# Second layer of a two-layer network: expert stage moved between two halves of the attention's units, its rows weighted ahead of the scatter

### Which function is being tuned?

```python
def _L1_attn_ref(in_features, W_q, W_k, W_v, W_o):      # 8 x 512 x 128
    Q, K, V = _apply_rope(proj(W_q)), _apply_rope(proj(W_k)), proj(W_v)
    scores = jnp.einsum('bhnd,bhmd->bhnm', Q, K) / jnp.sqrt(jnp.float32(D_K))
    scores = jnp.where(causal[None, None], scores, -jnp.inf)
    attn = jax.nn.softmax(scores, axis=-1)
    head = jnp.einsum('bhnm,bhmd->bhnd', attn, V)
    ...
    return jnp.einsum('bsi,oi->bso', head, W_o)

def _L1_ffn_ref(x, expert_sel, keys, values):
    sel = jax.nn.sigmoid(xf @ expert_sel.T)
    sel_val, sel_idx = jax.lax.top_k(sel, N_HEADS)      # 4 of 64
    gates = gates.at[jnp.arange(N)[:, None], sel_idx].set(sel_val)
    h = jnp.einsum('nd,kde->nke', xf, keys)
    scores = jax.nn.relu(h) * gates[:, :, None]
    out = jnp.einsum('nke,kev->nv', scores, values)
...
    x = x + s * g                                       # g = silu of the experts' sum
```

### What was edited?

The blocks of attention, output projection, experts and combination become two blocks. The routing block now also writes each token's four rows, each multiplied by its gate, on ScalarE. In the first new block GpSimd issues all 128 scatters at once, beside the first 16 attention units. All engines then run the experts' 48 groups, and after them the last 16 units, beside which GpSimd issues the 128 gathers, eight tiles ahead at most; VectorE adds the four rows of a tile with one reduction, twice within each unit. The copy of the values into `vaug` goes from GpSimd to ScalarE. The last block projects the attention's output and finishes the layer by batch rows, with a silu of 512 columns at a time. The bodies of `turn`, `first_layer`, `second_layer`, `turned`, `out` and `hide` are those of the old experts' block.

```diff
-def phase_attention(nc, d, s):
+def phase_second(nc, d, s):
...
-        def run(eng, unit, finish):
+        def run(eng, unit, experts):
             for hg in range(4):
                 unit(0, hg, True, False)
-            with eng.Fori(1, B - 1) as i:
+            with eng.Fori(1, HALVES) as i:
+                for hg in range(4):
+                    unit(i, hg, False, False)
+            experts()
+            with eng.Fori(HALVES, B - 1) as i:
                 for hg in range(4):
                     unit(i, hg, False, False)
             for hg in range(4):
                 unit(B - 1, hg, False, True)
-            finish()
...
@@ sync
+            def experts():
+                def fetch(i, r):
+                    g = i * 4 + r
+                    if at_least(i, 1):
+                        sp.wait_ge(outed, g - 3)
+                    weights(sp, g, r, (0, 1))
+                sp.wait_ge(sent, SENT)
+                for r in range(4):
+                    fetch(0, r)
+                with sp.Fori(1, QG) as i:
+                    for r in range(4):
+                        fetch(i, r)
+                sp.wait_ge(outed, GR)
+                sp.dma_start(s.x, d["x1"].rearrange("b (q p) e -> p (b q) e", p=P)).then_inc(x1_in, 16)
...
@@ tensor
+            def experts():
...
+                last = HALVES * 4
+                pe.wait_ge(maxed, (last + 2) * NG)
+                pe.wait_ge(raised, last * NG)
+                pe.wait_ge(top_ready, last + 1)
+                turn(0, 0)
...
+                second_layer(QG - 1, 3)
+                pe.wait_ge(u_ready, GR)
...
@@ vector
+            def add(i, r):
+                dve.wait_ge(arrived[r], (i - (HALVES - 1)) * (16 * K1))
+                t = (i - HALVES) * GOT + r
+                v.tensor_reduce(s.g[:, bass.ds(t, 1), :], got[:, r:r + 1, :, :].rearrange("p r c e -> p r e c"), AX.X, ALU.add).then_inc(added, 1)
-            def unit(i, hg, first, last):
+            def unit(i, hg, first, last, late):
...
+                    if late and g in (7, 9):
+                        add(i, hg * 2 + (g == 9))
...
@@ scalar
+            def copy_v(i, hg):
+                nc.scalar.activation(vaug[:, hg % 2, :, :, 0:DK], s.v[:, bass.ds(i * TQ, TQ), hg * 32:hg * 32 + 32].rearrange("p q (h c) -> p q h c", c=DK),
+                                     ACT.Copy).then_inc(v_ready, 1)
...
+                    if g == 5:
+                        copy_v(i, hg)
...
@@ gpsimd
-            def send(i, hg, first):
...
-                nc.gpsimd.tensor_copy(idx[:, r, :, :].rearrange("p c a -> p (c a)"), flat(s.place[:, bass.ds(n, 1), :])).then_inc(brought, 1)
-                nc.gpsimd.tensor_copy(xs[:, r, :], flat(s.xc[:, bass.ds(n, 1), :])).then_inc(brought, 1)
...
-            run(pool, unit, lambda: None)
+            for t in range(NT):
+                for c in range(K1):
+                    nc.gpsimd.indirect_dma_start(
+                        out=d["rows1"], out_offset=bass.IndirectOffsetOnAxis(ap=s.place[:, t, c:c + 1], axis=0),
+                        in_=s.gated[:, c - 1, t, :] if c else s.xc[:, t, :], in_offset=None, bounds_check=SLOTS1 - 1, oob_is_err=False).then_inc(sent, 16)
+            pool.wait_ge(sent, SENT)
...
+            for r in range(4):
+                pool.wait_ge(u_out[r], QG * 16)
+            for t in range(NT):
+                if t >= GOT:
+                    pool.wait_ge(added, t - GOT + 1)
+                for c in range(K1):
+                    nc.gpsimd.indirect_dma_start(
+                        out=got[:, t % GOT, c, :], out_offset=None, in_=d["rows1o"],
+                        in_offset=bass.IndirectOffsetOnAxis(ap=s.place[:, t, c:c + 1], axis=0)).then_inc(arrived[t % GOT], 16)

-def phase_attention_out(nc, d, s):
+def phase_last(nc, d, s):
...
         @block.scalar
+            for b in range(B):
+                act.wait_ge(turned, b + 1)
+                if b >= 2:
+                    act.wait_ge(projected, b - 1)
+                nc.scalar.activation(oT[:, b % 2, :, :], psT[:, b % 2, :, :], ACT.Copy).then_inc(oT_ready, 1)
+                nc.scalar.activation(s.g[:, rows(b), :], s.g[:, rows(b), :], ACT.Silu).then_inc(silued, 1)
         @block.vector
+            for b in range(B):
+                dve.wait_ge(projected, b + 1)
+                dve.wait_ge(silued, b + 1)
+                nc.vector.tensor_tensor(s.g[:, rows(b), :], s.g[:, rows(b), :], psS[:, b % 2, :, :], ALU.mult).then_inc(dv, 1)
+                dve.wait_ge(dv, b + 1)
+                nc.vector.tensor_tensor(s.x[:, rows(b), :], s.x[:, rows(b), :], s.g[:, rows(b), :], ALU.add).then_inc(finished, 1)

@@ phase_route1
         @block.scalar
+            def gate(c, t, out):
+                nc.scalar.activation(out, s.xc[:, t, :], ACT.Copy, scale=s.chosen[:, t, c:c + 1]).then_inc(gated, 1)
+            for c in range(1, K1):
+                for t in range(NT):
+                    gate(c, t, s.gated[:, c - 1, t, :])
+            act.wait_ge(gated, (K1 - 1) * NT)
+            for t in range(NT):
+                gate(0, t, s.xc[:, t, :])

-def phase_experts1(nc, d, s):
...
-def phase_combine1(nc, d, s):
...
```

More of the change, by code:

```diff
@@ L1516 @@
 VALUES, TURN_TOP, TURN_O = (1, 3, 5, 7), 3, 9
-def phase_attention(nc, d, s):
+HALVES = B // 2
+GOT = 8
+def phase_second(nc, d, s):
     with ExitStack() as ctx:
@@ L1541, in phase_attention @@
         psT = k.ps("psT", [P, TQ, HG, 32])
-        psM = k.ps("psM", [P, 512])
+        psM = k.ps("psM", [P, 2, 512])
+        group = lambda at, e: s.wide[:, at:at + 16 * e].rearrange("p (r t e) -> p r t e", t=4, e=e)
+        x, o, w = group(0, D), group(16 * D, D), group(32 * D, 2 * D)
+        half = lambda at: s.wide[:, at:at + 8 * P].rearrange("p (r t e) -> p r t e", t=4, e=P)
+        xT, hT = half(64 * D), half(72 * D)
+        banks = lambda ps: ps[:, :, :].rearrange("p r (t e) -> p r t e", t=4)
+        psX, psH, psU = banks(psA), banks(psB), banks(psM)
+        got = s.xc[:, :, :].rearrange("p (r c) e -> p r c e", c=K1)
         (loaded, dv, consts, minus_ready, minus_in, ld0, ld1, ld2, ld3, mr0, mr1, mr2, mr3, scored, maxed, top_turned, top_ready, rev_scored, raised, v_ready, summed,
-         o_copied, o_turned, o_ready, wiped, sent0, sent1, brought, passed, pe_passed) = k.sems(
+         o_copied, o_turned, o_ready, wiped, sent, pe_passed, x_turned, xT_ready, hidden, hT_ready, outed, u_ready, added, x1_in) = k.sems(
             "loaded dv consts minus_ready minus_in ld0 ld1 ld2 ld3 mr0 mr1 mr2 mr3 scored maxed top_turned top_ready rev_scored raised v_ready summed "
-            "o_copied o_turned o_ready wiped sent0 sent1 brought passed pe_passed")
-        sent = (sent0, sent1)
+            "o_copied o_turned o_ready wiped sent pe_passed x_turned xT_ready hidden hT_ready outed u_ready added x1_in")
         ld, row_in = (ld0, ld1, ld2, ld3), (mr0, mr1, mr2, mr3)
+        x_in, w_in, u_out = k.sems("x_in0 x_in1 x_in2 x_in3"), k.sems("w_in0 w_in1 w_in2 w_in3"), k.sems("u_out0 u_out1 u_out2 u_out3")
+        arrived = k.sems(" ".join(f"got{r}" for r in range(GOT)))
         block = ctx.enter_context(nc.Block())
-        def run(eng, unit, finish):
+        rows_in = d["rows1"].rearrange("(g t p) e -> g p t e", t=4, p=P)
+        rows_out = d["rows1o"].rearrange("(g t p) e -> g p t e", t=4, p=P)
+        QG = GR // 4
+        SENT = NT * K1 * 16
+        def run(eng, unit, experts):
             for hg in range(4):
                 unit(0, hg, True, False)
-            with eng.Fori(1, B - 1) as i:
+            with eng.Fori(1, HALVES) as i:
[3 more added lines that the diff above has]
+            with eng.Fori(HALVES, B - 1) as i:
                 for hg in range(4):
@@ L1559, in run, with weights @@
                 unit(B - 1, hg, False, True)
-            finish()
+        def weights(eng, g, r, tiles):
+            for t in tiles:
+                e = eng.value_load(s.tile_expert[0:1, bass.ds(g * 4 + t, 1)], min_val=0, max_val=E1 - 1)
+                eng.dma_start(w[:, r, t, :], d["keys_values"][bass.ds(e, 1)].rearrange("a p h -> (a p) h")).then_inc(w_in[r], 16)
         @block.sync
@@ L1593, in _ @@
                 row(n, n)
-            run(sp, unit, lambda: None)
+            run(sp, unit, experts)
+            sp.wait_ge(x1_in, 16)
         def max_groups(g):
@@ L1710, in unit, with turn, first_layer, second_layer @@
                         turn_o(n - 2, hg % 2)
[L1712 to L1716, removed]
+            def turn(i, r):
+                g = i * 4 + r
+                pe.wait_ge(x_in[r], i * 16 + 16)
+                if at_least(g, 2):
+                    pe.wait_ge(xT_ready, g - 1)
+                for t in range(4):
+                    ins = nc.tensor.transpose(psX[:, r % 2, t, :], x[:, r, t, :], s.ident[:, :])
+                ins.then_inc(x_turned, 1)
+            def first_layer(i, r):
+                g = i * 4 + r
+                pe.wait_ge(xT_ready, g + 1)
+                pe.wait_ge(w_in[r], i * 64 + 64)
```

(285 more changed lines are left out.)

111 lines of the change are left out of this document (2 added, 109 removed).

### What does the profiler show before the change?

One profiled execution on the slowest core, in us unless ns is written; L12 is line 12 of the kernel. 1 busy time (PEld: TensorE's weight loads), 2 busy tenths in 40 slices (PEclk: granted clock), 3 DMA queues, 4 the chain that ended last, 5 costly groups with the idle time before them and its releaser, 6 DMA issues. The chain is left out here.

```text
span 2129.8 us, 73657 instructions
## 1 busy us (share of the span) xinstructions
PE 1283.4 (60%) x26634; PEld 923.7 (43%) x26634; DVE 1266.3 (59%) x2588; ACT 777.9 (37%) x1142; POOL 974.2 (46%) x1226
## 2 busy tenths in 40 slices
PE   4500006599999999999913245218888986773000
PEld 2200005488887888888713233103333336663000
DVE  5585527366666666666679668876777742211333
ACT  3554312244444444444421122104666662332000
POOL 4357754454554555455313122112454443443776
PEclk9755558799999999999955567557999998997555
DMA  2054446555555555556454023122444425996222
GB/s 59 21 163 133 132 123 176 109 100 100 92 101 94 104 95 101 101 92 102 67 177 129 20 78 115 64 62 74 116 116 105 116 57 179 308 306 200 62 67 62
DMA packets 240113, 238.29 MB, mean 112 GB/s; under 512 B 29311, under 2 KB 210109, under 8 KB 240057
## 3 DMA queue, kind: packets, MB, share of 16 engines
q1 hardware_dynamic: 204425, 171.52, 33.9%
q0 software_dynamic: 21808, 53.48, 10.3%
q10 hardware_dynamic: 13824, 12.59, 1.9%
HBM read 146.90 MB, written 93.62 MB: 113 GB/s over the span
## 5 line engine op out<-in xcount | busy, mean ns | idle before, releaser
L838 DVE TENSOR_TENSOR c_aq<-c_q,c_a 128x256 f32<-128x256 f32 x1024 | 432.3, 425 | 244.5 <-PE c_q L776 216.8
L776 PE MATMUL c_q<-c_aq,c_rot 64*64 64x128 f32 x8192 | 423.7, 271 | 3.1 <-issue 3.1
L852 ACT ACTIVATE c_a<-c_args,c_half_ln 128x1024 f32<-128x1024 f32 x258 | 287.7, 1115 | 367.3 <-PE c_args L728 367.2
L789 PE MATMUL c_ys<-c_aq,c_cy 64*64 64x256 f32 x4096 | 314.6, 377 | 1.8 <-issue 1.8
L764 PE MATMUL c_q<-s_mv,s_st 64*64 64x128 bf16 x4104 | 258.1, 222 | 6.5 <-issue 1.5
L1806 ACT ACTIVATE a_pt<-a_psB 128x512 f32<-128x512 f32 (+1 forms) x352 | 184.6, 557 | 193.8 <-PE a_psB L1645 192.1
L1746 DVE TENSOR_REDUCE a_top<-a_psA 128x1 f32<-128x512 f32 (+3 forms) x352 | 212.4, 639 | 67.0 <-PE a_psA L1645 65.4
L776 PEld LDWEIGHTS c_q<-c_aq,c_rot 64*64 64x64 f32 x8192 | 228.2, 134 | 35.8 <-issue 2.3
L721 PE MATMUL c_args<-s_alog,c_sel 64*64 64x512 bf16 x1032 | 209.4, 383 | 20.5 <-DMA s_marg<-lnp 17.5
L728 PE MATMUL c_args<-s_marg,c_sel 56*64 56x256 bf16 x2064 | 205.8, 275 | 0.0
L1625 PE MATMUL a_psA<-a_key,a_q 48*64 48x512 bf16 (+3 forms) x1024 | 150.6, 321 | 78.1 <-DMA a_key<-qk 44.9
(11 more groups left out here) (307 smaller groups left out, 2756.6 us busy)
## 6 DMA issues: line engine op xcount, KB each, us to landing
hdp<-t_hparts SPq DMA_DIRECT2D x96, 128.0 KB
s_st<-st SPq DMA_DIRECT2D x128, 96.0 KB
s_mv<-hdp SPq DMA_DIRECT2D x128, 96.0 KB
s_mv<-hdp SPq DMA_DIRECT2D x256, 48.0 KB
rows<-s_zeros SPq DMA_DIRECT2D x32, 384.0 KB
a_q<-qk SPq DMA_DIRECT2D x64, 192.0 KB, 3.5
a_key<-qk SPq DMA_DIRECT2D x64, 192.0 KB, 4.4
x_x<-rows POOLq DMA_DIRECT2D x48, 256.0 KB, 5.1
```

The lines of the kernel that those rows point to most:

```text
L776: ins = nc.tensor.matmul(q[64 * y:64 * y + 64, half, x, 0:P], rot[64 * x:64 * x + 64, slot, v, :], aq[64 * x:64 * x + 64, j % 4, y, cols], ...
L789: ins = nc.tensor.matmul(ys[64 * y:64 * y + 64, x, 0:DI], cy[64 * x:64 * x + 64, slot, y, 64 * v:64 * v + 64], aq[64 * x:64 * x + 64, j % ...
L838: nc.vector.tensor_tensor(aq[:, j % 4, :, cols], q[:, half, :, 0:P], a[:, j % RING_A, :, cols], ALU.mult).then_inc(aq_ready, 1)
L852: ins = nc.scalar.activation(a[:, at:at + 2, :, :].rearrange("p u y e -> p u (y e)"), args[:, :, :], ACT.Tanh, bias=half_ln2[:, 0:1], scal ...
```

### What were the times without the change?

| what | value |
|---|---|
| time, median of 3 runs | 2137.61 us (2133.74 to 2142.87) |
| the profiled execution's own time | 2131.37 us |
| its span in the trace | 2129.8 us |
| TensorE busy | 1283.4 us (60%) |
| VectorE busy | 1266.3 us (59%) |
| GpSimd busy | 974.2 us (46%) |
| ScalarE busy | 777.9 us (36.5%) |
| mean DMA rate | 112 GB/s |
| from the first scatter to the end | 1424.4 us to 2129.8 us |

### What happened to the run time?

The kernel now needs 7.7% less time.

The changed kernel takes 1975.44 us (median of 4 runs, 1973.83 to 1979.06) against 2140.24 us of the kernel before on the same chip: a ratio of 0.9231, 95% interval 0.9205 to 0.9257, so faster by 7.4 to 8.0%. The profiled execution has a span of 1973.6 us.

The account below looks back on a forecast made before the run. Attention was taken to bound the first 16 units, DMA the experts and GpSimd's gathers the last 16 units. 177 + 178 + 170 + 27 = 552 us against 708 us, 156 us less, gave 1980 us, range 1955 to 2015 us.

Parts of the forecast that it names:

- First half: Attention's start and first 16 units: 128 scatters, 164 us, stay hidden beside about 176 us of attention; near 177 us.
- Experts: Experts' groups between the two attention parts: bound by DMA, they keep their traffic and take 178 us.
- Second half: Last 16 attention units: GpSimd's 128 gathers, 159 us, set the pace; 170 us with starting, the residual's load and draining.
- Last block: End of the layer: two VectorE operations of 512 columns for each of 8 rows, 18 us; 27 us with start and store.
- The way to be wrong: Indirect transfers beside attention take twice 1.28 and 1.24 us: each half grows about 150 us, to 2280 us; slower: chance 0.02.

Follow-up runs that it names:

- half the gathers: The changed kernel with only two of each tile's four gathers (64 instead of 128), VectorE's additions unchanged: 1967.38 us.
- both: The changed kernel with two of each tile's four gathers and VectorE adding only 16 of the 128 columns: 1960.17 us, with a wide spread.

### Why was the prediction right?

Predicted were 1980 us, 1955 to 2015 us; measured 1975.4 us. The main cause is shown: GpSimd's 128 gathers, which stood alone at the end of the kernel before for 161 us with TensorE idle, now run beside the last 16 units of the attention. With only this undone, the gathers started after the attention's last unit, the kernel took 2117.6 us, 142 us more than with the change. All the rest of the change (rows weighted by their gates before the experts, one reduction in place of four operations, a silu of 512 columns at a time, fewer blocks) is worth 18 us, 0.6 to 1.0%, of which no part was measured by itself.

The prediction added four stages. They came out so, counted from 1421.9 us:

| stage | predicted | measured |
|---|---|---|
| attention's start and first 16 units, with all scatters | 177 us | 180.3 us |
| experts | 178 us | 176.7 us |
| last 16 units with all gathers | 170 us | 177.6 us |
| last block | 27 us | 17.1 us |
| sum | 552 us | 551.7 us |

That the sum is right to less than a microsecond is luck: the first and the third stage were put 3.3 and 7.6 us too short, the second and the last 1.3 and 9.9 us too long.

**First half.** It was said that 128 scatters issued in a row would take 164 us and stay below the attention. They took from 1423.8 to 1591.3 us, and their last rows had landed at 1592.8 us; TensorE left the attention at about 1601.4 us. So the scatters were hidden, with 9 us to spare. The attention itself was not slower: the 16th unit's first exponential started at 1593.0 us, and at 1593.2 us in the kernel before. The 3.3 us come from the reading of the old trace, where the cut at 1597 us lay within the 16th unit and not at its end. That the gating would hide in the routing holds: the stage began at 1421.9 us, and at 1421.5 us before.

**Experts.** They were said to keep their traffic and so their time. They did, at 281 GB/s and a DMA share of 0.91. The start holds a pause that the prediction did not name. TensorE waited 7.8 us before its second expert matmuls at 1611.1 us, for a copy on ScalarE. Once through with the attention, at 1602.6 us, ScalarE issued eight loads of weights in a row, 7.9 us, before it made that copy (timeline: start, duration, what, idle time before it; ACTq is ScalarE's sequencer):

```profile
1602.57 7.88 ACTq L1579 DMA_DIRECT2D s_wide<-keys_values  x8
1610.49 1.08 ACT L1941 ACTIVATE s_wide<-a_psA 128x512 f32<-128x512 f32 x2 [8.38 <-issue]
1611.14 2.08 PE L1768 MATMUL a_psB<-s_wide 128*128 128x128 f32 x8 [7.83 <-ACT s_wide L1941]
```

The scatters had landed 9.8 us before these loads, so they were not what held them up. The pause is not new: in the kernel before ScalarE issued the same eight loads for 7.8 us, from 1773.1 us, before its first copy. So it lay within the 178 us already, and the total stayed the same.

**Second half.** It was said that GpSimd sets the pace, with 159 us of gathers and 11 us for start and end. The 159 us were met: 159.0 us from the first gather's start to the last one's, no wait between. The 11 us were 18.6 us: 7.9 us from the attention's restart until the experts' last stores had landed, and 10.7 us behind the last gather's start. The prediction's sum had no term for VectorE's additions, 32 of 1.03 us, nor for what their waits stop. The starts of ScalarE's exponentials, eleven a unit, give the units' times in the traces. The kernels with the additions of an eighth of the columns sum 16 of the 128:

| kernel | first two units | next twelve | last two and the way to the last block |
|---|---|---|---|
| the change | 32.9 us | 122.6 us | 21.6 us |
| half the gathers | 26.7 us | 121.1 us | 21.6 us |
| additions of an eighth | 32.7 us | 116.7 us | 23.1 us |
| both | 26.5 us | 112.1 us | 21.6 us |
| gathers and additions behind the attention | 19.6 us | 111.8 us | the gathers follow, not the last block |

These are single traces, but twelve units of the first half, which none of the edits touches, took 112.0 to 112.7 us in all five. Two things lengthen the stage. In the first two units it is 13.3 us: the first addition stands in the first unit and waits 7.9 us for its four gathers, TensorE stands for 8.25 us behind it, and its granted clock falls to 1.2 GHz for about 17 us; no run parts the pause from the clock. In the next twelve it is 10.8 us. There the units take 10.2 us each, where they take 9.3 us without gathers and additions, and the gathers of two tiles take 8 x 1.25 = 10.0 us. With half the gathers the units still take 10.1 us, with the small additions 9.7 us, and with both 9.3 us. So GpSimd's gathers do not set the length alone: two chains of almost one length do, and to take from one of them uncovers the other. The stage was 7.6 us shorter with half the gathers, 4.5 us with the small additions and 16.8 us with both.

**Last block.** This term was mis-sized: 27 us were put, 17.1 us measured. Two operations of 512 columns for each of eight batch rows were estimated at four times the 285 ns of 128 columns, 1.14 us each. They took 0.69 us:

```profile
1959.87 0.69 DVE L2088 TENSOR_TENSOR s_wide<-s_wide,ao_psS 128x512 f32<-128x512 f32 x1 [3.64 <-ACT s_wide L2080]
1960.59 0.69 DVE L2090 TENSOR_TENSOR s_wide<-s_wide 128x512 f32<-128x512 f32 x1
```

Sixteen such operations are 11 us, not 18 us; start and store were 6 us, not 9 us. On a straight line through the two sizes (690 - 285) / 384 is 1.05 ns a column, which leaves 0.15 us an operation that do not grow with the columns. VectorE was not the only limit here: the chain that ended last ran over TensorE's matmuls, without a gap from 1960.3 to 1968.1 us, at 1.33 us a batch row.

**The way to be wrong.** Slower was said to need indirect transfers that take twice as long beside the attention. None did: a gather took 0.947 us beside the attention and 0.959 us in the kernel before, where no attention ran, with 0.30 us of issue either way. The Trainium skill names one thing that could have slowed them, on the page "SBUF — State Buffer", section "SBUF: two separate sides": while VectorE runs an operation in a mode that takes both of its ports, GpSimd is locked out and cannot write descriptors. No run here shows such a lock: GpSimd's idle time between gathers is 0.30 us with VectorE busy for 132 of 178 us, as with 60 of 161 us before. But 125 of these 132 us were reductions, and no run put another kind of work there.

### What carries over to other kernels?

A stage that is bound by issuing transfers on one engine, with the matrix engine idle, can be hidden if its data can be had while another stage still has work. Here that took splitting the attention's independent units into two halves with the experts between, so that both the scatter before the experts and the gather behind them had something to run beside. Compare the length of what is moved with the length of what it is moved beside (164 us against 152 us here, each alone): the gain is at most the shorter of the two. It was 138 us by these stages, since the two together took 178 us and not 164 us. When two chains come out within some per cent of each other, shortening one gives little, as 25 us of VectorE's work gave 4.5 us.

Look also at what stands behind a wait on the same engine. The first addition, placed in the first unit after the experts, waited for gathers that could not be there yet, and the maxima behind it, TensorE and its clock paid for it: the first two units took 13.3 us longer than without gathers and additions. To place the first additions some units later was not run. By an estimate from the runs it would give about 4.5 us at most, since the kernel with the small additions, in which VectorE's additions waited for gathers to the end, still took 173.1 us for this stage.

### What did the runs show of the hardware?

VectorE's reduction of four rows of 128 columns, read with a stride of 512 bytes within each sum, took 1.03 us for 512 elements, while the attention's reduction of as many neighbouring elements from PSUM (the memory that TensorE writes to) took 0.68 us. With 64 elements the strided one took 0.26 us, so an element costs (1031 - 258) / 448 = 1.7 ns. One read side by side costs (684 - 554) / 128 = 1.0 ns, from the two sizes of the attention's reductions in the kernel with the change, 1500 to 1580 us (columns: busy us, mean ns):

```profile
L1836 DVE TENSOR_REDUCE a_top<-a_psA 128x1 f32<-128x512 f32 x36 | 23.1, 684 | 3.9 <-PE a_psA L1683 3.9
L1836 DVE TENSOR_REDUCE a_top<-a_psA 128x1 f32<-128x384 f32 x34 | 17.5, 554 | 3.0 <-PE a_psA L1683 2.3 <-issue 0.4
```

The two reductions differ in the memory that they read, in how many sums they write (128 against 1) and in the operation (a sum against a maximum) as well as in the stride, and no run parts these. The Trainium skill, page "SBUF — State Buffer", section "Door 1: The DMA port swizzle", says that SBUF works in lines of 16 bytes and that each access that crosses to a new line pays a penalty; it gives no size, and the 1.7 against 1.0 ns agree with it without proving it.
